# A two-layer graph network on one core: issuing the experts' weight loads from the stage that places the rows

## The edit

The call that issues the 25 loads moves from the end of SyncE's program in the router's block to the start of its program in the block of `place_rows`, ahead of its wait for the gates and their store. Nothing else is changed.

```diff
@@ router_stage, block of the router
                 sp.wait_ge(s_kept[0], 16 + 16 * (TILES // 2 + 1))
                 sp.wait_ge(s_kept[1], 16 + 16 * (TILES // 2))
                 sp.wait_ge(s_x, 16)
-                load_expert_weights(nc, sp, k)
 
             @block.vector
             def _(dve):
@@ place_rows
         with nc.Block() as block:
             @block.sync
             def _(sp):
+                load_expert_weights(nc, sp, k)
                 sp.wait_ge(s_g, 1)
                 sp.dma_start(k.expert_rows[:, C:ROW].rearrange("(t p) e -> p t e", p=P), gates[:, :, :]).then_inc(s_stored, 16)
                 sp.wait_ge(s_stored, 16)
```

## What the kernel has to compute

```python
xn = (x - mu) * jax.lax.rsqrt(var + EPS) * gamma + beta
logits = jnp.einsum('bsd,de->bse', xn, Wr) + br
top_vals, top_idx = jax.lax.top_k(logits, K)          # K = 2 of E = 8
w = jax.nn.softmax(top_vals, axis=-1)
w_full = jnp.einsum('bsk,bske->bse', w, jax.nn.one_hot(top_idx, E, dtype=w.dtype))
for e in range(E):
    h = jax.nn.gelu(jnp.einsum('bsd,dh->bsh', xn, W1[e]) + b1[e], approximate=False)
    y_e = jnp.einsum('bsh,hd->bsd', h, W2[e]) + b2[e]
    y = y + y_e * w_full[..., e, None]
```

## The kernel as it stood

| | |
|---|---|
| median of 3 runs | 6452.47 us (6446.03 to 6454.43) |
| the profiled execution, and its span | 6455.95 us, 6454.1 us |
| TensorE busy | 5670.4 us (88%) |
| VectorE busy | 2957.3 us (46%) |
| mean granted TensorE clock | 0.942 |
| router's last tiles, weight loads | to about 5834 us |
| placing of the rows | 5834.25 to 5866.67 us |
| lists for gathering | 5868.94 to about 5918 us |
| first gather of rows for the experts | 5919.88 us |

### Profiler output for the unedited kernel

One profiled execution on the slowest core, in us unless ns is written; L12 is line 12 of the kernel. 1 busy time (PEld: TensorE's weight loads), 2 busy tenths in 40 slices (PEclk: granted clock), 3 DMA queues, 4 the chain that ended last, 5 costly groups with the idle time before them and its releaser, 6 DMA issues. The chain is left out here.

```text
span 6454.1 us, 96611 instructions
## 1 busy us (share of the span) xinstructions
PE 5670.4 (88%) x27664; PEld 4094.5 (63%) x27665; DVE 2957.3 (46%) x7595; ACT 1174.0 (18%) x2511; POOL 2983.5 (46%) x2946
## 2 busy tenths in 40 slices
PE   7589999999978769999999999759999999655997
PEld 6457777777745647777777777536666666344664
DVE  8644444444368555555454545241211221365443
ACT  0132222222122121211111111140000000320221
POOL 0126666666511225454545454216767767101554
PEclk9999999999989789999999999879999999756999
DMA  1123333333310133333333333225656665323334
GB/s 63 46 88 103 102 103 103 102 105 104 91 57 6 39 108 129 104 130 105 129 106 128 107 128 106 100 81 183 185 180 184 186 181 179 120 81 88 57 57 86
DMA packets 384132, 700.25 MB, mean 108 GB/s; under 512 B 130838, under 2 KB 273046, under 8 KB 380351
## 3 DMA queue, kind: packets, MB, share of 16 engines
q0 software_dynamic: 144768, 368.14, 21.1%
q1 hardware_dynamic: 225182, 318.45, 14.8%
q10 hardware_dynamic: 14112, 12.85, 0.6%
HBM read 536.99 MB, written 168.58 MB: 109 GB/s over the span
## 5 line engine op out<-in xcount | busy, mean ns | idle before, releaser
L510 POOL DMA_INDIRECT e_rows<-table,e_edge x2592 | 2585.6, 998 | 2008.3 <-issue 957.4
L733 PE MATMUL e_dense<-wide,x 128*120 128x256 f32 x7938 | 1780.4, 381 | 0.0
L733 PEld LDWEIGHTS e_dense<-wide,x 128*120 128x120 f32 x7938 | 1429.5, 183 | 286.7 <-issue 45.0
L564 PE MATMUL e_total<-e_rows,e_hot 128*64 128x256 f32 x5184 | 1220.2, 390 | 98.6 <-DMA e_rows<-table,e_edge 93.4
L564 PEld LDWEIGHTS e_total<-e_rows,e_hot 128*64 128x64 f32 x5184 | 697.8, 140 | 555.2 <-issue 131.4
L543 DVE TENSOR_TENSOR wide<-wide,e_total 128x128 f32 x324 | 93.6, 289 | 1966.2 <-PE e_total L572 1924.6
L753 PE MATMUL e_bank<-x,e_heavy 104*128 104x490 bf16 (+4 forms) x2592 | 525.3, 303 | 0.0
L678 DVE TENSOR_SCALAR x<-code_id,e_code 104x490 bf16<-104x490 bf16 x1728 | 514.7, 370 | 0.0
L702 ACT ACTIVATE x<-e_bank 128x490 f32<-128x490 f32 x648 | 366.9, 588 | 492.4 <-PE e_bank L753 491.0
L753 PE MATMUL e_bank<-x 104*128 104x490 bf16 (+2 forms) x1296 | 388.6, 308 | 53.6 <-DVE e_heavy L683 53.6
L551 ACT ACTIVATE e_by_node<-e_total 64x256 f32<-64x256 f32 x324 | 122.2, 377 | 1592.1 <-PE e_total L564 1481.8
(11 more groups left out here) (401 smaller groups left out, 6005.8 us busy)
## 6 DMA issues: line engine op xcount, KB each, us to landing
adjacency_blocks<-x SPq DMA_DIRECT2D x27, 2940.0 KB, 9.3
x<-adjacency_blocks SPq DMA_DIRECT2D x81, 720.0 KB, 4.3
e_rows<-table,e_edge POOLq DMA_INDIRECT x2592
x<-adjacency_blocks SPq DMA_DIRECT2D x27, 780.0 KB, 4.4
table<-wide SPq DMA_DIRECT2D x147, 128.0 KB, 1.7
x<-x_rows SPq DMA_DIRECT2D x14, 896.0 KB, 11.1
x<-in_x_in SPq DMA_DIRECT2D x1, 6272.0 KB, 28.3
normed_rows<-ky_xn SPq DMA_DIRECT2D x49, 128.0 KB, 1.7
```

The costliest lines, as they stand in the source:

```text
L510: nc.gpsimd.indirect_dma_start(out=self.rows[:, j, m, :], out_offset=None, in_=k.table, in_offset=bass.IndirectOffsetOnAxis(ap=self.edge[b ...
L564: last = self.nc.tensor.matmul(self.total[j][0:WINDOW, 0:C], self.hot[:, j, m, :], self.rows[:, j, m, :], start=(m == 0), stop=(m == SUB - 1))
L733: product = self.nc.tensor.matmul(self.out[0:VIRTUAL, 0:C], self.block[:, t, :], self.k.rows[:, t, :], start=(t == 0), stop=(t == TILES - 1))
```

## Forecast, written ahead of the run

SyncE's issuing of 25 loads at the handover was taken to bound the kernel. 24.6 us gained, 7 us given back to the store, saves 17.5 us: 6452.5 - 17.5 = 6435 us, 8 times in 10 between 6427 and 6443.

## Measured

About level: a run takes 0.28% less time than it did.

The changed kernel takes 6435.72 us (median of 14 runs, 6426.61 to 6444.23); beside it the kernel before took 6452.73 us (14 runs). The ratio is 0.9972, 95% interval 0.9963 to 0.998: faster, by 17.0 us (by the interval, 13 to 24 us). The profiled execution has a span of 6436.5 us, against 6454.1 us, at a granted clock of 0.943 against 0.942.

The account below looks back on a forecast made before the run.

Parts of the forecast that it names:

- The handover: Router block's end: without SyncE's 25 load issues, VectorE begins placing 0.45 us after its last operation, 24.6 us earlier.
- The chain beside the traffic: Placing block: VectorE's chain keeps its 32.4 us beside the loads and ends at 5842.1 us.
- The store ends the block: Placing block: the gates' store, not the chain, ends it near 5849.1 us, giving back 7 us of the 24.6.
- Why the store is late: Placing block: the store stands behind the loads in SyncE's order; its packets queue behind weights until near 5843.6 us.
- What comes behind: After the placing block: everything starts 17.5 us earlier, and the weights land well before they are multiplied.

## Review

### Why the prediction was right

The kernel was 17.0 us faster, 17.5 us had been forecast, and the main cause is the one named: SyncE no longer stands 25 us in the router's block to issue the loads, so VectorE's idle time ahead of the placing fell from 25.08 to 0.32 us, and some 7.5 us of that are given back to the gates' store. The stretch of the trace in which this happens became 17.23 us shorter (59.72 to 42.49 us). That the times agree to half a microsecond is partly luck: their interval reaches from 13 to 24 us.

- **The handover.** The prediction took 24.6 us from VectorE's idle time at the handover, all but the 0.45 us of the block's end. The idle time fell from 25.08 to 0.32 us, 24.76 us. The cause of that idle time was tested: with the same bytes in 4 issues instead of 25, left in the old place, VectorE still idled 24.73 us and the kernel did not become faster (1.0001). SyncE is held by the amount that it has to move, not by the number of issues; the change lets the placing, which does not need the weights, run meanwhile.
- **The chain beside the traffic.** VectorE's chain that places the rows was taken to keep its 32.4 us beside the loads, and did.
- **The store ends the block.** The prediction had the block end 39.4 us after the placing begins. The store landed after 40.0 us (issued 25.6 us into the block, 14.4 us to land), and the next stage began 2.2 us later; before the change it began 2.27 us after the chain's end. Two small errors partly cancel: the traffic was to end 33.9 us into the block and the store 5.5 us behind it, while the last load landed after 35.5 us and the store 4.5 us behind it. Of the 24.76 us, 7.5 us were given back: 9.79 us from the chain's end to the next stage, instead of 2.27 us. Taking the wait for the store out of the block, with the loads and the slow store left in, brought all of it back: from the router's last operation to the next stage 34.87 us, against 42.49 us with the change and 59.72 us before. So did moving the loads one stage later (34.97 us).
- **Why the store is late.** Here the prediction's step was too simple. It said that the store's packets queue behind the weights in SyncE's order. With the store issued by ScalarE, in a queue of its own and as soon as the gates were ready, it took 21.9 us to land and only 2.3 of the 7.5 us came back. The other 5.2 us are paid for sharing the DMA engines with the traffic, not for the place in the order. The sum came out right because either way the store landed only after the last weights: 4.5 us after them with the change, 2.0 us after them from ScalarE.
- **What comes behind.** It was taken to move as a whole: the making of the lists for gathering took 50.94 us in both kernels, and the weights had landed at about 5848.4 us, well before the first gather of rows at 5906.00 us.

### What to carry to other kernels

A large load at the end of a block can keep its issuer there for most of the transfer, here 25 of some 34 us, in 25 issues as in 4; put it at the start of a block whose other engines have work that does not need it. Then look for a small DMA in that block that is waited for: here it landed only when the traffic was through, on either of two queues. Move that wait to its consumer, or put the load in a block that waits for no DMA; here either made the stretch about 7.5 us shorter still.

### What was not expected of the hardware

A store of 196 KB that lands in 6.1 us on idle DMA engines took 21.9 us beside loads at some 370 GB/s (by the DMA view), although it was alone in its queue. Behind them in the same queue it took 14.4 us, but from a later issue: it landed 40.0 us after the loads began, against 37.7 us from its own queue.

And the issue of a load of 1 MB, which took 1.63 us as the last of 25, took 19.54 us as the last of four large ones, while the issue of 4 MB just ahead of it, with 6 MB issued before, took 0.59 us. The time of an issue is not its own cost alone; what decides which issue is held, no run shows.
